# Reordering the last quarter's work of a local attention across TensorE, VectorE, GpSimd and ScalarE

### What does this kernel compute?

```python
def _L3_attn_ref(x, w_qkvw, w_out):            # x is the normed latent array
    H = 16; G = 4; HD = 2
    qkvw = x @ w_qkvw
    q, k, v, w = ...                           # split in 4 x 4 parts, restacked over the batch
    q, k, v = (shp(q), shp(k), shp(v))         # (B*G, ., H, HD)
    w = w.reshape(B * G, H, -1, HD)
    scores = q @ k.swapaxes(-2, -1) * HD ** -0.5      # 16 x 16 for each position
    attn = softmax(scores)
    o = (attn @ v).swapaxes(1, 2).reshape(B, S, dim)
    return o * w.reshape(B, S, dim) @ w_out

x = x + _L3_attn_ref(_layernorm(x), ...)
x = x + _L3_ffn_ref(x, ...)                    # begins with a layernorm of rows, with gain and shift
```

### What was edited?

GpSimd's products of both end units stand together, ahead of four passes over the older units 10 and 11 that stood ahead of them or between them. VectorE's two products stand together, ahead of the first two residuals. TensorE adds the products of both end units before it subtracts the maxima of either. For end unit 1, GpSimd weighs both features; VectorE's weighing of it is gone, and so is ScalarE's second exponential of it. The last residual stands behind the rows of the first three quarters. A wait on the unit's own total is added ahead of its reciprocal in `mix_dve`.

```diff
@@ pe: the last quarter
         add_products(0)
+        add_products(1)
         subtract(0)
-        add_products(1)
         subtract(1)
@@ act: the end units
-            e.activation(banks, banks, ACT.Exp, scale=float(2 ** -0.5)).then_inc(*T.done("m3_exp_again", u))
+            if u == 0:
+                e.activation(banks, banks, ACT.Exp, scale=float(2 ** -0.5)).then_inc(*T.done("m3_exp_again", u))
@@ pool: weighed(u)
-            e.tensor_tensor(self.by_four(self.vp[u][:, 0, :]), self.ex[u].rearrange("p j (h g) -> p j h g", g=self.NP),
-                            spread(self.at_end(u, 2, 0), self.wide_end, 2), ALU.mult).then_inc(*T.done("m3_weighed", ("end", u)))
+            for f in range(1 + u):
+                m = e.tensor_tensor(self.by_four(self.vp[u][:, f, :]), self.ex[u].rearrange("p j (h g) -> p j h g", g=self.NP),
+                                    spread(self.at_end(u, 2, f), self.wide_end, 2), ALU.mult)
+            m.then_inc(*T.done("m3_weighed", ("end", u)))
@@ pool: the order
-        for what, U in rest[:-2]:
+        for what, U in rest[:2]:
             self.pass_pool(e, T, what, U)
         products(0)
-        for what, U in rest[-2:]:
+        products(1)
+        for what, U in rest[2:]:
             self.pass_pool(e, T, what, U)
-        products(1)
         weighed(0)
         weighed(1)
@@ mix_dve
         total, mixed = self.total[:, u, :], sums.rearrange("p (e r) -> p e r", e=2)
+        for w in T.due(("m3_total", U)):
+            e.wait_ge(*w)
         e.reciprocal(total, total).then_inc(*T.step())
@@ dve: weigh(u)
             e.reciprocal(total, total).then_inc(*T.step())
+            if u:
+                return
             for w in T.due(("m3_exp_again", u)):
                 e.wait_ge(*w)
@@ dve: the order
         products(0)
+        products(1)
         for q in range(2):
             residual(q, q)
-        products(1)
         self.mix_dve(e, T, mixes[0], self.mixed)
...
         mix(0)
         mix(1)
-        for q in range(2, NQ):
-            residual(q, q - 2)
-            self.after.begin_rows_dve(e, T, q - 2)
-        self.after.begin_rows_dve(e, T, NQ - 2)
+        residual(2, 0)
+        for q in range(NQ - 1):
+            self.after.begin_rows_dve(e, T, q)
+        residual(3, 1)
```

### Where does the old version spend its time?

The page is one execution under the profiler, slowest core; times in us unless marked ns, Lnnn a source line. Parts: engine busy times, 40 slices in busy tenths (PEclk is TensorE's granted clock), DMA queues, the critical chain, the costliest instruction groups (busy, mean ns, idle before and its releaser), DMA issues.

```text
span 2071.0 us, 50593 instructions
## 1 busy us (share of the span) xinstructions
PE 1750.5 (85%) x20216; PEld 1179.8 (57%) x20216; DVE 1345.5 (65%) x3579; ACT 1045.4 (50%) x2706; POOL 905.2 (44%) x1086
## 2 busy tenths in 40 slices
PE   6678999999988789998878789999999996457596
PEld 4323556666654556654556666676776774135386
DVE  6799996576665555455681277666867776667422
ACT  5445664488764742233612356666666662125153
POOL 2243454556651524221513242226758666433533
PEclk9878999999999999999878999999999998766588
DMA  8000000100008100044033301100010000040197
GB/s 359 1 1 0 0 1 1 77 5 5 5 7 344 66 3 0 1 174 174 4 111 100 99 20 42 31 12 21 11 27 17 10 11 1 13 175 8 57 299 232
DMA packets 60428, 130.68 MB, mean 63 GB/s; under 512 B 16713, under 2 KB 38940, under 8 KB 54560
## 3 DMA queue, kind: packets, MB, share of 16 engines
q1 hardware_dynamic: 56896, 121.32, 16.4%
q0 software_dynamic: 3296, 6.12, 0.9%
HBM read 107.97 MB, written 20.12 MB: 62 GB/s over the span
## 4 chain that ended last, share of the span: by engine, by line
PE 53%; DVE 18%; issue 14%; ACT 8%; DMA 3%; POOL 2%; SPq 2%; POOLq 1%; DVEq 0%; ACTq 0%
PE PS L3245 4%; PE PS L2516 4%; PE PS L424 3%; PE PS L3292 3%; PE PS L3277 2%; PE PS L3276 2%; PE PS L3234 2%; PE PS L460 2%; PE PS L2316 2%; PE PS L1521 2%; PE PS L4243 2%; PE PS L4252 2%; PE PS L1082 1%; DVE arena L253 1%; PE PS L3284 1%
## 5 line engine op out<-in xcount | busy, mean ns | idle before, releaser
L321 POOL TENSOR_TENSOR arena<-arena 128x4 f32<-128x4 f32 (+3 forms) x109 | 118.9, 1091 | 382.7 <-DVE arena L264 259.9
L1655 POOL TENSOR_TENSOR arena<-arena 128x128 f32<-128x128 f32 x448 | 164.7, 405 | 51.9 <-PE PS L1703 16.3
L3360 ACT ACTIVATE arena<-PS,arena 128x289 f32<-128x289 f32 x256 | 127.8, 504 | 73.0 <-DVE arena L3474 69.9
L3474 DVE TENSOR_REDUCE arena<-PS 128x1 f32<-128x289 f32 x256 | 113.6, 455 | 71.9 <-PE PS L3245 67.3
L3245 PE MATMUL PS<-arena 128*128 128x289 f32 x512 | 150.6, 417 | 10.5 <-ACT arena L3360 7.6
L1258 POOL TENSOR_TENSOR arena<-arena 128x512 f32<-128x512 f32 x64 | 85.1, 1330 | 109.5 <-DVE arena L1403 109.5
L1610 ACT COPY arena<-PS 32x128 f32<-32x128 f32 x384 | 99.8, 260 | 20.5 <-PE PS L1511 16.5
L3245 PEld LDWEIGHTS PS<-arena 128*128 128x128 f32 x512 | 87.4, 191 | 34.6 <-ACT arena L3360 16.5
L3203 POOL TENSOR_TENSOR arena<-arena 128x1024 f32<-128x1024 f32 x14 | 33.0, 2359 | 159.8 <-ACT arena L3351 159.8
L3488 DVE TENSOR_TENSOR arena<-PS,arena 128x580 f32<-128x580 f32 x128 | 97.6, 762 | 4.4
L368 PE MATMUL PS<-arena 128*128 128x512 f32 x166 | 89.9, 677 | 9.5 <-DVEq L4559 8.7
(11 more groups left out here) (463 smaller groups left out, 4765.0 us busy)
## 6 DMA issues: line engine op xcount, KB each, us to landing
arena<-in_ctx SPq DMA_DIRECT2D x32, 1091.0 KB
arena<-in_f_w SPq DMA_DIRECT2D x39, 514.0 KB
arena<-in_ctx SPq DMA_DIRECT2D x16, 834.0 KB, 23.5
lists<-arena SPq DMA_DIRECT2D x8, 1040.0 KB, 12.1
arena<-in_f_w SPq DMA_DIRECT2D x32, 256.0 KB
arena<-in_ctx SPq DMA_DIRECT2D x16, 512.0 KB
arena<-in_mid SPq DMA_DIRECT2D x1, 3796.5 KB, 12.4
arena<-in_late SPq DMA_DIRECT2D x1, 3204.0 KB, 11.1
```

The source lines that it names most:

```text
L321: e.tensor_tensor(x, x, half.broadcast_to(list(x.shape)), ALU.pow).then_inc(*T.done("norm_root", tag))
L1655: k = e.tensor_tensor(dst[:, b], spread(src[:, b, :], [P, HG, S], 1), spread(self.g.C["headmask"], [P, HG, S], 2), ALU.mult)
L3360: e.activation(self.weights(n, k, 0, UL), PS[:, self.score_bank(n, k), 0:UL], ACT.Exp, bias=self.st[:, h, k:k + 1], accum_out=self.st[:, h ...
L3474: e.tensor_reduce(self.st[:, n % 2, k:k + 1], PS[:, self.score_bank(n, k), 0:UL], AXX, ALU.max, negate=True).then_inc(*T.done("k3_least", ...
```

### How long did it take before?

| what | value |
|---|---|
| median of three runs | 2063.73 us |
| profiled execution: time, span | 2072.85 us, 2071.0 us |
| PE / DVE / ACT / POOL busy over the span | 85% / 65% / 50% / 44% |
| the layer's own work, by the timeline | about 1727.9 to 1832.4 us of the span |
| DVE, product of an end unit (L3964) | 4.10 us from 1739.20, 3.68 us from 1753.72 |
| DVE, weighing of end unit 0, of end unit 1 (L3984) | 3.55 us from 1789.47, 3.50 us from 1796.12 |
| ACT, one exponential of an end unit (L3813, L3815) | 1.88 us, 1.87 us |
| DVE, small operations of the first residual (L267, L273) | 2.82 us, 2.55 us |
| the same of the second residual | 0.17 us, 0.17 us |
| DVE, rows of one quarter (L287, L295, L300) | 0.16 + 1.14 + 1.14 us |

### What happened to the run time?

New time over old: 0.9968, so close to no change.

The changed kernel takes 2057.75 us (median of 20 runs, 2048.75 to 2065.83), against 2064.41 us before (20 runs, 2055.07 to 2073.47). The ratio is 0.9968, 95% interval 0.9956 to 0.9979: 6.7 us faster, a third of the 20 us forecast, and above the forecast range.

What follows compares the result with a forecast made beforehand. The prediction took a chain across engines, not any one engine, as the bound where the change acts. 15 us at the last mix plus 5 us at the seam gave 20 us, so 2044 us, range 2036 to 2054.

Steps and rivals of the forecast that it cites:

- The 16.52 us in which VectorE waits for the second unit's sums go away: Before end unit 1's maxima: VectorE's 16.52 us idle wait for TensorE's sums goes, since both products are made before it.
- GpSimd's and VectorE's products run one after the other, 17.2 us for four: End units' products: the two engines' products taken as serialised, 2 x 4.88 + 2 x 3.7 = 17.2 us, to about 1757.
- About 3 us come back as contention: Up to end unit 0's maxima: GpSimd's remaining work comes later, so about 3 us of the removed wait return.
- end unit 0's maxima end near 1766: After the products: end unit 0's maxima end near 1766 and not 1763, as GpSimd's remaining work runs 3 to 6 us later.
- Unit 1's maxima then follow at once.: On VectorE: end unit 1's maxima start directly after end unit 0's, near 1766, without the 16.52 us wait.
- Dropping VectorE's weighing of one unit saves its 3.5 us, hidden on GpSimd: End unit 1: VectorE loses 3.5 us; GpSimd's weighing grows from 5.5 to 11 us, hidden up to about 1 us.
- Rows of two quarters in the idle time of the seam, 4.9 us: Before the last residual: two quarters' rows, 4.9 us, fit into VectorE's 8.73 us of idle time.
- The rival: Products block both engines through residuals, mix and unit 11; only 5 us at seam kept, that much lost: 2064 us, chance 0.08.
- 15 + 5: Total gain: last mix ends 15 us earlier, near 1796 instead of 1810.8, plus 5 us at the seam: 20 us.

### Why was the prediction right in sign and wrong in size?

**The main cause.** The change was forecast to give 20 us and gave 6.7 (ratio 0.9968, 0.9956 to 0.9979). What is left is the work at the seam and the weighing moved to GpSimd; the new order of the products, forecast as the largest part, gave nothing in sum. The measure here is the stretch from VectorE's first product of the last quarter to the next layer's first transpose: 97.7 us before, 89.2 us after. With the order of the products taken back and all else changed it was 89.4 us.

The gain of the new order was eaten on VectorE, mostly by small operations in SBUF that do not end until GpSimd's running pass over 1,024 or 2,048 columns ends. In the changed kernel these holds come to 14.0 us. Of them 8.6 us lie in the norm statistics of the first two residuals (2.83 + 2.55 + 1.86 + 2.07, less 4 x 0.17) and 5.3 us in VectorE's mix of an older unit, unit 11 (sum, division and multiplication by w; 5.78 less 0.45). Before the change they came to 5.0 us. VectorE's two large products, which GpSimd also holds, took another 4.1 us more (11.85 instead of 7.78). Together these 13.0 us use up the 13.4 us by which its idle time for TensorE's sums fell. Behind that stands a second cause: PSUM banks 0 and 1 hold the first two residuals' rows, and the sums could not go on until VectorE had read them.

What the runs show of each:

- *The hold in the mix.* One wait was added to the changed kernel and nothing moved: GpSimd may not begin the end units' weighing before VectorE's mix of unit 11 is done. The mix's multiplications took 0.45 us and the stretch fell from 89.2 to 85.6 us. In a kernel with the banks read early and the statistics behind the last mix, three tiny multiplications took 16.0 us beside three GpSimd passes, and the stretch was 90.4 us. The same wait took it to 76.3 us and the kernel to 2045.46 us (0.9895, 0.9867 to 0.9924).
- *The holds in the statistics.* Each held operation ended within 0.04 us of a GpSimd pass, and the same operations took 0.17 us each behind the last mix, where GpSimd ran nothing large. What these holds alone cost the kernel no run here shows.
- *The banks.* With banks 0 and 1 read between the two products the second unit's maxima started 3.2 us earlier and the stretch fell to 83.0 us. The rest of that came by luck: the mix slipped past GpSimd by 0.5 us.

Point by point:

- *The 16.52 us in which VectorE waits for the second unit's sums go away.* Nearly so: 3.17 us remained. But the time reappeared ahead of it as the longer products and the holds. The maxima of that unit started 5.6 us earlier, where the forecast means about 15 (from 41.5 us into the stretch to 26.8).
- *GpSimd's and VectorE's products run one after the other, 17.2 us for four.* Right: 16.6 us. The Trainium skill, "SBUF — State Buffer", section "SBUF: two separate sides", calls the port pair that the two engines share "an exclusive lock, not a bandwidth split". The trace agrees: with the residuals' additions between the two products, VectorE's second one took 7.15 us beside GpSimd's and its first, which began first, 3.64.
- *"About 3 us come back as contention"; end unit 0's maxima end near 1766 (26.8 us in).* This is the step that failed, in size: 13.0 us came back. Those maxima ended 31.6 us in, and another 5.3 us went in the mix behind them. The holding had been reckoned for the large products and not for the operations on 4 or 64 columns, though the kernel before showed two of them at 2.82 and 2.55 us. The Trainium skill says on the same page, in "Who interferes with whom", that a VectorE instruction with two SBUF inputs contends with a GpSimd instruction that reads SBUF, and that one with at most one, outside the two-port modes, does not. The trace agrees for the first: two multiplications of the mix, with both operands in SBUF, took 5.78 us beside a running GpSimd pass. It agrees for others with a single SBUF operand: the large weighing, whose other operand is in PSUM, kept its 3.5 us and the reciprocal on 4 columns its 0.18 us. But the `tensor_scalar` operations of the statistics, also with a single SBUF operand, were held (2.83, 1.86 and 2.07 us instead of 0.17); in which mode they ran no run here shows.
- *"Unit 1's maxima then follow at once."* This step failed too, as a wait that the prediction had left out. TensorE could not add into bank 1 until VectorE had read the second residual's rows out of it, 21.9 us into the stretch; then its 14 us for the remaining sums came whole. The prediction did not look at which banks the sums write to. With the banks read early the maxima came 3.2 us sooner, and VectorE's own list was then the limit.
- *Dropping VectorE's weighing of one unit saves its 3.5 us, hidden on GpSimd.* Right: with the seam alone changed the stretch was 92.9 us, with the moved weighing as well 89.4. In the changed kernel GpSimd ended its weighing at 1807.80 and VectorE asked for the result only at 1812.34.
- *Rows of two quarters in the idle time of the seam, 4.9 us.* Right: 97.7 to 92.9 us with nothing changed but the rows of the first three quarters put ahead of the last residual. Of this, 1.6 us did not reach the end: the next layer's 16 transposes took 3.67 us at a granted clock of 0.50, where the kernel before had 1.97 us at 1.00.
- *The rival: GpSimd and VectorE block each other through residuals, mix and unit 11, and nothing is won but the seam.* Its mechanism is what happened, and it had been given little chance (0.08 for a change within 0.5%, where the measured ratio of 0.9968 lies). It was wrong in two points: the second unit did start earlier, by 5.6 us, and GpSimd's longer weighing held nobody.

In sum the forecast was 15 + 5; measured were 3.7 at the last mix, 4.8 at the seam and -1.6 from the clock, 6.9 us.

### What carries over to other kernels?

When work is moved so that GpSimd and VectorE run at the same time, list VectorE's small operations in SBUF that now fall beside a long GpSimd pass: here `tensor_tensor` with both operands in SBUF and `tensor_scalar` were held, while a reciprocal (0.18 us) and a reduction (2.27 us) beside such a pass were not. Charge each of them the rest of the running pass, and a whole pass each where GpSimd's passes stand back to back. If they are on the chain that sets the end and GpSimd has time to spare, let GpSimd wait until they are through: a wait added to it was worth 3.6 us in one kernel here and 14.1 us in another. And before sums are moved ahead of other work, look which PSUM banks they write and who must read those first. Splitting that reader here, so that only the read stands early, gave 6.2 us, of which about 3 came from the banks and the rest by luck.

### What did the runs show of the hardware that was not expected?

- GpSimd's passes run back to back leave VectorE one held operation each. In the kernel with the statistics behind the last mix, the mix's three multiplications, 0.29 + 0.45 us without GpSimd, took 5.01 and 10.97 us beside three passes of 16.55 us in all; GpSimd itself lost nothing (16.51 to 16.57 us in the five kernels in which the three ran together). That adding a wait makes the kernel faster follows from this.
- TensorE's clock at the seam did not follow the length of its idle time. Windows of the kernel before and of the kernel after, over the four warming multiplications and over the transposes behind them; columns: window, us, busy time of PE, PEld, DVE, ACT and POOL, granted clock, DMA share, GB/s.

```profile
1832.40:1836.30 3.90, 3.75 (x4) 1.18 (x4) 1.94 (x8) 0.00 (x0) 3.72 (x5) 0.50 0.00 0
1836.80:1838.90 2.10, 2.03 (x17) 2.00 (x18) 2.10 (x9) 1.05 (x2) 2.02 (x6) 1.00 0.92 380
```

```profile
1834.80:1838.70 3.90, 3.75 (x4) 1.18 (x4) 1.98 (x8) 0.00 (x0) 3.76 (x5) 0.50 0.00 0
1839.20:1842.70 3.50, 3.48 (x17) 3.48 (x18) 2.98 (x9) 1.17 (x2) 1.97 (x6) 0.50 0.99 411
```

The four multiplications ran at 0.50 (1.2 GHz) and took 3.75 us in both, and the transposes followed 4.38 and 4.37 us after their start; only before the change had the clock risen to 1.00 (2.4 GHz) by then. TensorE had been idle for 7.87 us ahead of them before and 3.02 us after. With the statistics late and no wait added it had been idle for 3.03 us, and yet had the full clock for the transposes (1.97 us). In the other five kernels, idle for 3.02 or 3.03 us too, the transposes took 3.67 or 3.68 us. What decides it stays open; it is worth 1.6 us either way.
